# Routing's map in two passes, with the gathered rows' halves made before the logits arrive

## What was changed

The map is made in two passes of 32 matmuls over the same weights `OR`: first the row numbers (39 columns, bank 7), then the two gate halves and the choice (117 columns, bank 6). VectorE announces the first operand when the first product and `OR` are there, and makes the other three products afterwards. `row_hi` and `row_lo`, which make the halves of the rows that are gathered, stand before the logits are read. The gates and destinations are worked out after block 0's turned columns are copied, and ScalarE waits for the gates only from block 2 on, where it first uses them.

```diff
 # TensorE
-                pe.wait_ge(map_in, 1)
-                for c in range(32):
-                    mm = pe.matmul(bank(7)[:, 0:4 * NBLK], OR[:, :, c], OBX[:, :, :, c].rearrange("p v b -> p (v b)"),
-                                   start=(c == 0), stop=(c == 31))
-                mm.then_inc(map_rdy, 1)
+                for n, (o, v0, v1) in enumerate(((7, 0, 1), (6, 1, 4))):
+                    pe.wait_ge(map_in, n + 1)
+                    for c in range(32):
+                        mm = pe.matmul(bank(o)[:, 0:(v1 - v0) * NBLK], OR[:, :, c],
+                                       OBX[:, v0:v1, :, c].rearrange("p v b -> p (v b)"), start=(c == 0), stop=(c == 31))
+                    mm.then_inc(map_rdy, 1)
 # ScalarE
                 norm(3, 7)
+                row_hi(3)
                 act.wait_ge(lg_rdy, 2)
                 act.copy(tile_logits(1), lbank(1, 1)[:, 0:64].rearrange("p (a e) -> p a e", e=8)).then_inc(lg_read, 1)
-                row_hi(3)
                 gates()
...
-                act.wait_ge(gate_rdy, 1)
                 for b in range(8):
+                    if b == 2:
+                        act.wait_ge(gate_rdy, 1)
                     step(b, b % 4, b // 4)
 # VectorE
                 dve.wait_ge(kcol_set, 1)
+                row_lo(3)
                 list(top_two(1))
...
-                for v, a in enumerate((row_id, gate2h, gate2l, second)):
-                    dve.tensor_tensor(OBX[:, v, :, :], OB, a.unsqueeze(1).broadcast_to(shape), ALU.mult)
+                dve.tensor_tensor(OBX[:, 0, :, :], OB, row_id.unsqueeze(1).broadcast_to(shape), ALU.mult)
                 ins = dve.tensor_tensor(OR, numbers, pos_h.unsqueeze(1).broadcast_to([P, P, 32]), ALU.is_equal)
                 ins.then_inc(map_in, 1)
-                row_lo(3)
+                for v, a in enumerate((gate2h, gate2l, second)):
+                    ins = dve.tensor_tensor(OBX[:, v + 1, :, :], OB, a.unsqueeze(1).broadcast_to(shape), ALU.mult)
+                ins.then_inc(map_in, 1)
...
                 dve.scalar_tensor_tensor(row_i, pad_row, float(P - 1), bank(7)[:, 0:NBLK], ALU.add, ALU.add).then_inc(row_rdy, 1)
-                (gate, dst_f, pad_odd, dst_i from bank(7): 7 instructions)
...
                 columns(0, 0)
+                dve.wait_ge(map_rdy, 2)
+                (the same 7 instructions, gates and choice now from bank(6))
                 for b in range(4):
                     step(b, b)
```

More of the change, by code:

```diff
@@ L1486, in ffn1 @@
                 dve.scalar_tensor_tensor(row_i, pad_row, float(P - 1), bank(7)[:, 0:NBLK], ALU.add, ALU.add).then_inc(row_rdy, 1)
[L1487 to L1496, removed]
                 def columns(b, odd):
@@ L1531, in ffn1 @@
                 columns(0, 0)
+                dve.wait_ge(map_rdy, 2)
+                link(dve.tensor_copy(gate, bank(6)[:, 0:NBLK]))
+                dve.scalar_tensor_tensor(gate, bank(6)[:, NBLK:2 * NBLK], 1.0 / 2048, gate, ALU.mult,
+                                         ALU.add).then_inc(gate_rdy, 1)
+                dve.wait_ge(row_rdy, 1)
+                link(dve.tensor_tensor(dst_f, bank(6)[:, 2 * NBLK:3 * NBLK], row_i, ALU.add))
+                odd_cols = bank(7)[:, 0:NBLK - 1].rearrange("p (b t) -> p b t", t=2)[:, :, 1]
+                link(dve.tensor_scalar(pad_odd, odd_cols, 0.0, float(P + NTOK), ALU.is_equal, ALU.mult))
+                odd_dst = dst_f[:, 0:NBLK - 1].rearrange("p (b t) -> p b t", t=2)[:, :, 1]
+                link(dve.tensor_tensor(odd_dst, odd_dst, pad_odd, ALU.add))
+                dve.tensor_copy(dst_i, dst_f).then_inc(dst_rdy, 1)
                 for b in range(4):
```

## The program it belongs to

```python
t = t + _L1_ffn_ref(_ln_t(t), router_w, w1, w2, w3)

def _L1_ffn_ref(x, router_w, w1, w2, w3):
    flat = x.reshape(-1, C)                       # 2048 x 64
    logits = flat @ router_w.T                    # 2048 x 8
    probs = jax.nn.softmax(logits, axis=-1)
    topk_probs, topk_idx = jax.lax.top_k(probs, 2)
    topk_probs = topk_probs / (jnp.sum(topk_probs, axis=-1, keepdims=True) + 1e-09)
    gates = jnp.einsum('nk,nke->ne', topk_probs, jax.nn.one_hot(topk_idx, 8))
    h1 = jnp.einsum('nc,ehc->neh', flat, w1)
    h3 = jnp.einsum('nc,ehc->neh', flat, w3)
    h = jax.nn.silu(h1) * h3
    y = jnp.einsum('neh,ech->nec', h, w2)
    return jnp.einsum('ne,nec->nc', gates, y)
```

## The kernel as it stood

| | |
|---|---|
| time, median of 3 runs | 400.08 us (398.4 to 402.18) |
| profiled execution | 397.53 us, span 395.7 us |
| TensorE busy | 293.1 us (74%) |
| VectorE busy | 269.8 us (68%) |
| ScalarE busy | 215.8 us (55%) |
| GpSimd busy | 169.9 us (43%) |
| mean granted TensorE clock, whole span | 0.855 |
| granted clock, 264.5 to 273.8 us (the map's matmuls) | 0.50, TensorE busy 9.07 of 9.3 us |
| granted clock, 276 to 285 us (first blocks) | 0.55, TensorE busy 6.85 of 9.0 us |
| granted clock, 285 to 300 us (blocks) | 1.00, TensorE busy 14.45 of 15.0 us |

### Profiler output for the unedited kernel

One profiled execution on the slowest core, in us unless ns is written; L12 is line 12 of the kernel. 1 busy time (PEld: TensorE's weight loads), 2 busy tenths in 40 slices (PEclk: granted clock), 3 DMA queues, 4 the chain that ended last, 5 costly groups with the idle time before them and its releaser, 6 DMA issues.

```text
span 395.7 us, 13247 instructions
## 1 busy us (share of the span) xinstructions
PE 293.1 (74%) x5303; PEld 200.7 (51%) x5303; DVE 269.8 (68%) x576; ACT 215.8 (55%) x423; POOL 169.9 (43%) x129
## 2 busy tenths in 40 slices
PE   0279969998955979885646855126899999999960
PEld 0255656554633522221546834113887878787840
DVE  3784863689996665558550244893598989898963
ACT  3555716666743667676551514400477777777750
POOL 5300055058530156789500140002477777777640
PEclk9999988999995559999659975555699999999995
DMA  4203775643005289940002600002111111111105
GB/s 156 51 4 70 149 216 107 145 133 108 5 3 184 108 327 407 421 174 2 0 3 73 232 0 2 0 0 113 41 32 43 36 41 43 38 36 41 35 16 161
DMA packets 31177, 37.19 MB, mean 94 GB/s; under 512 B 20964, under 2 KB 23524, under 8 KB 29716
## 3 DMA queue, kind: packets, MB, share of 16 engines
q1 hardware_dynamic: 28628, 32.55, 25.1%
q0 software_dynamic: 2496, 3.84, 3.2%
HBM read 29.33 MB, written 7.14 MB: 92 GB/s over the span
## 4 chain that ended last, share of the span: by engine, by line
PE 64%; DVE 16%; issue 6%; DMA 5%; ACT 5%; SPq 3%; POOL 2%; POOLq 0%; DVEq 0%; ACTq 0%
PE ps L851 17%; PE ps L862 5%; PE ps L509 5%; PE ps L477 3%; PE ps L760 3%; PE ps L590 2%; PE ps L815 2%; PE ps L622 2%; DMA arena<-in_w 2%; PE ps L603 2%; PE ps L773 2%; PE ps L550 2%; PE ps L463 2%; PE ps L455 2%; PE ps L863 2%
## 5 line engine op out<-in xcount | busy, mean ns | idle before, releaser
L851 PE MATMUL ps<-arena 128*128 128x128 f16 x936 | 76.0, 228 | 2.1 <-issue 2.0
L1061 ACT ACTIVATE arena<-ps 128x384 f32<-128x384 f32 x78 | 38.2, 490 | 52.2 <-PE ps L851 49.9
L851 PEld LDWEIGHTS ps<-arena 128*128 x936 | 55.5, 100 | 12.9 <-issue 4.5
L1161 POOL DMA_INDIRECT arena<-rows_x,arena x39 | 38.4, 985 | 53.9 <-DVE arena L1486 42.1
L1523 DVE TENSOR_TENSOR arena<-ps,arena 128x384 f32<-128x384 f32 x78 | 43.3, 555 | 11.0 <-ACT arena L1061 8.7
L1173 POOL DMA_INDIRECT parts<-arena x39 | 39.2, 1005 | 21.3 <-DVE arena L1512 14.6
L1111 POOL TENSOR_TENSOR arena<-arena 128x1024 f32<-128x1024 f32 x8 | 23.0, 2890 | 56.0 <-DMA arena<-c_dram 56.0
L1508 DVE TENSOR_TENSOR arena<-arena 128x384 f16<-128x384 f32 x78 | 43.0, 551 | 0.1
L1137 POOL TENSOR_TENSOR arena<-arena 64x768 f16<-64x768 f32 x16 | 26.2, 1646 | 30.8 <-ACT arena L985 30.7
L1047 ACT CAST arena<-arena 128x384 f16<-128x384 f32 x78 | 39.2, 503 | 0.2 <-DVE arena L1523 0.2
L862 PE MATMUL ps<-arena 128*128 x234 | 38.0, 227 | 1.0 <-DVE arena L1508 0.7
(11 more groups left out here) (203 smaller groups left out, 595.1 us busy)
## 6 DMA issues: line engine op xcount, KB each, us to landing
arena<-in_wc SPq DMA_DIRECT2D x8, 1024.0 KB, 9.4
arena<-in_w SPq DMA_DIRECT2D x16, 384.0 KB, 6.4
c_dram<-arena SPq DMA_DIRECT2D x32, 128.0 KB, 2.9
arena<-c_dram SPq DMA_DIRECT2D x16, 256.0 KB, 4.4
arena<-in_w SPq DMA_DIRECT2D x1, 1536.0 KB, 6.8
arena<-in_numbers SPq DMA_DIRECT2D x1, 1024.0 KB, 6.1
rows_x<-arena SPq DMA_DIRECT2D x1, 1024.0 KB, 3.9
arena<-parts SPq DMA_DIRECT2D x8, 128.0 KB, 2.6
```

What stands on the lines that cost most here:

```text
L851: mm = pe.matmul(bank(2 * w + half)[:, c * P:(c + 1) * P], wt.rearrange("p a n -> p (a n)"), xb[b % 2][:, i * P:(i + 1) * P], start=(i == ...
L1061: act.activation(s32[half], bank(half)[:, 0:HALF], ACT.Silu).then_inc(s_rdy, 1)
L1161: pool.indirect_dma_start(xg[b % 4], None, rows_x, bass.IndirectOffsetOnAxis(ap=row_i[:, b:b + 1], axis=0)).then_inc(gathered[b % 4], 16)
```

## Timing with the edit

Run time went down by 1.5%.

The changed kernel takes 393.15 us (392.35 to 394.12, 4 runs) against 399.24 us (398.08 to 402.18, 4 runs) of the kernel before. The ratio is 0.985, with an interval of 0.981 to 0.990. By the medians that is 6.1 us less.

A forecast was written before the change was run, and what follows sets the result against it. The chain from map operands through map, gathers and first block was taken to bound the start of the experts; gains of 1.6 us (load plus columns) or about 4 us (either alone) led to 397.5 us, range 394.5 to 400.3.

The forecast's parts named there:

- head start: At the map's start on TensorE: the first pass waits for one VectorE product instead of four, 2.2 us less.
- The path and its order: Before the expert blocks: row numbers, gathers and TensorE's map set the start; the second pass precedes the first transposes, free at 276.4.
- The size of the two passes: TensorE's map: load and columns add up, 187 and 252 ns per matmul, 6.0 and 8.0 us; gain 1.6 us.
- A second sum in the forecast: TensorE's map: load or columns alone set the time, passes take 4.7 and 6.8 us; gain about 4 us.
- The halves of the rows: VectorE 2.49 us and ScalarE 2.18 us, moved into VectorE's 4.85 us logits wait: no cost or gain; store ends earlier.
- The gates beside block 0: On VectorE, 1.3 us placed under 2.8 us of block 0's matmuls: no effect.
- The clock: At the first expert blocks: late gates and second pass delay their eviction, so the clock rises later, giving 401.5 us.
- The forecast's way to a slower kernel: First blocks' eviction delayed by late gates and second pass, clock rising later: 401.5 us; slower by over 1% given 0.04.

## Looking back

### Why the prediction was wrong

The kernel became 6.1 us faster by the medians (399.24 to 393.15 us, ratio 0.985), 5.91 us of it seen in the profiled execution; 397.5 us with a range of 394.5 to 400.3 were forecast. The main cause of the gain is that the four values of the map no longer hold each other up. The row numbers come from a short first pass, and TensorE makes the rest of the map, 6.85 us, while GpSimd gathers the first two blocks. In the kernel before, TensorE stood for 5.05 us between the map and the first expert matmul, with row numbers, gather, landing and transposes in it; after the change it is 0.79 us. That is 4.26 us. The other 2.16 us are the head start, as the first pass waits for one of VectorE's products and not for four, and 0.51 us go to the additional matmuls. The sum is 5.91 us from the logits to the first expert matmul, and from there to the end both kernels take 117.0 us. With the map made in one pass again and all else of the change kept, the kernel took 397.68 us against 397.24 before: without the split there is no gain.

Point by point:

**The path and its order: right.** The forecast said that row numbers, gathers and TensorE's map set the start of the blocks, that the second pass would stand before the first transposes and be the last to end, and that an earlier first block carries through to the end. All three hold. From the first expert matmul to the end it was between 116.8 and 117.1 us in all six profiled kernels.

**The head start: right.** The first pass waits for one product instead of four; 2.2 us were forecast for it, 2.16 were measured. With both passes made to wait for all products the first expert matmul came 2.15 us later than in the changed kernel, and the ratio to the kernel before was 0.993 (0.989 to 0.997), where the changed kernel had 0.985.

**The size of the two passes: wrong, and this is the failed step.** A map matmul with 156 columns came every 284 ns, and its weight load was recorded with 148 ns. The forecast let the load and the columns add up and so gave 187 ns for 39 columns and 252 ns for 117, 14.0 us for the two passes and a gain of 1.6 us. (Exactly, 148 ns and the other 136 ns spread over 156 columns give 182 and 250 ns, which changes little.) They took 86 and 214 ns, 9.59 us. The 4.4 us between 14.0 and 9.6 are what this sum lacked: 1.6 + 4.4 = 6.0, and 5.91 were measured. A second sum in the forecast, with load or columns alone as the limit, had 4.7 and 6.8 us and a gain of 4 us; it was right for the second pass (6.85 us), and wrong for the first (2.74 us), where it held the recorded 148 ns for a floor. The 397.5 us lie between the two sums.

A recorded duration of an instruction that is pipelined isn't its distance: the loads of the first pass are recorded with 152 ns in the median, and the matmuls, each with its own load, come every 86. The trace of the kernel before could have told it. Its 16 rank matmuls (8 to 128 columns) each load 128 by 128 fp16 weights too, at the same granted clock of 0.50 (loads: ns min/median/max; matmuls: start us, us):

```profile
L808 PEld LDWEIGHTS ps<-arena x16: 104/141/151, 251.3 to 252.3; 128*128 128x128 f16 x16
251.36 1.13 PE L808 MATMUL ps<-arena 128*128 128x128 f16 x16
```

With loads recorded at 141 ns, all 16 took 1.13 us, 71 ns each. Neither a load that adds to the columns nor a floor of 148 ns fits that.

What sets the distance with 117 and 156 columns is the reading of the moving columns. They lie 64 bytes apart in the map: 284/156 and 214/117 are both 1.82 to 1.83 ns per column, where the experts' dense columns take 0.90 ns (24 matmuls of 128 columns in 2.77 us) at the same granted clock of 0.50, the level of 1.2 GHz. With the map's operand laid dense, the 117 columns came every 105 ns, 0.90 ns per column, and the pass took 3.37 us. With 39 columns it is not the columns alone: at 1.82 ns they want 71 ns, and 86 were measured; what adds the 15 ns is not known. These 15 ns, 32 times, are the 0.51 us that the split costs, and the rest of the loads was hidden behind the columns all along. In the Trainium skill, "SBUF — State Buffer", in the note on cachelines under "Door 1: The DMA port swizzle", lines of 16 bytes are named, with a penalty for each access that goes to a new one. The factor of two on columns 64 bytes apart agrees with this in direction; the page gives no factor, and the size of the line was not tried.

**The halves of the rows: half right.** It was said that moving them ahead of the logits costs nothing and gains nothing. That the store of the rows ends earlier was said too, and given no price. It costs nothing: VectorE waited 4.85 us for the logits before and still waits 0.56 us. By themselves they gain nothing either: with one pass as before and only the halves and gates moved, the kernel took 397.68 us against 397.24 (ratio 1.001, 0.997 to 1.005). But the split needs them. With the halves put back behind the map's products, VectorE's 2.4 us and the 3.8 us of the rows' store end after the row numbers are there, the first gather is issued at 274.66 us, almost when TensorE is done with the map, and the ratio is 0.993: 3.1 of the 5.9 us are lost. The forecast judged that part against the kernel before, where there was room, and not against the shorter path that the rest of the change makes.

**The gates beside block 0: right as far as seen.** The seven small instructions stand under the first block's matmuls, and the experts' stage isn't longer (117.06 us against 116.99). They were not put back alone, so what they give is not shown.

**The clock: not the cause.** The granted clock was 0.50 through the map in every kernel. It rose to 1.00 about 5.5 us after the first expert matmul in the kernel before (at 284.2 us) and 3.8 us after it in the changed kernel (at 278.5 us). The stage of the experts is no shorter for it, 117.06 against 116.99 us; why not was not looked for. The forecast's way to a slower kernel, a later rise of the clock and 401.5 us, did not come.

### What to carry to other kernels

When a product feeds both a transfer's addresses and values that are needed later, make the addresses first and let the engine do the rest in the transfer's latency; then check that everything else the transfer waits for, here the store of the rows, is done by that time as well, for otherwise half of the gain stays behind. Size a split of a matmul from the distance between matmuls and two or more widths, not from the recorded duration of the weight load: if it grows in proportion to the columns, these set it and hide the loads, and a split costs little (here 0.51 us for 32 more matmuls). Judge each part of a change on the path that the other parts leave.

### What the runs showed of the hardware

- TensorE read fp16 moving columns 64 bytes apart at 1.82 ns each (284 ns for 156 columns, 214 for 117) and neighbouring ones at 0.90 ns (105 ns for 117), both at a granted clock of 0.50.
- With 39 columns, a matmul with a new set of 128 by 128 weights (strided by 64 bytes) came every 86 ns with strided and every 68 ns with dense columns, while its weight load was recorded with 152 and 170 ns in the median.
- VectorE wrote a product of 1,248 fp16 elements per partition in 0.80 us with its neighbours side by side and in 5.65 us with 312 bytes between them, 4.5 ns per element. The rearrangement that took 4.1 us off the map's matmuls (9.59 to 5.54 us) cost far more on VectorE: its four products took 21.7 us instead of 3.1.
